# Routing layer 0's last batch inside layer 1's first scan, with experts at seven pieces per four states

**Trace summary.** The page is one execution under the profiler, slowest core; times in us unless marked ns, Lnnn a source line. Parts: engine busy times, 40 slices in busy tenths (PEclk is TensorE's granted clock), DMA queues, the critical chain, the costliest instruction groups (busy, mean ns, idle before and its releaser), DMA issues. The chain is left out here.

```text
span 2226.5 us, 18705 instructions
## 1 busy us (share of the span) xinstructions
PE 1926.7 (87%) x5143; PEld 881.5 (40%) x5143; DVE 1385.3 (62%) x1896; ACT 851.1 (38%) x1372; POOL 1051.2 (47%) x923
## 2 busy tenths in 40 slices
PE   8846778779788796589999994999999999999997
PEld 2211233334233242134444442545445555555553
DVE  6799999889889989678888886563311111111100
ACT  5746555546464543555655551110011111111111
POOL 0057776666676665777777775110651110111111
PEclk9968799899899998599999997899999999999999
DMA  5098300302303102558769666212656665666554
GB/s 198 25 310 193 151 10 13 149 15 78 121 13 118 48 10 113 189 212 310 282 221 353 237 217 226 72 57 86 215 161 183 183 181 165 170 186 173 181 164 150
DMA packets 102626, 341.64 MB, mean 153 GB/s; under 512 B 16944, under 2 KB 17968, under 8 KB 84480
## 3 DMA queue, kind: packets, MB, share of 16 engines
q1 hardware_dynamic: 89008, 312.09, 40.8%
q0 software_dynamic: 13520, 28.40, 5.8%
HBM read 276.53 MB, written 65.74 MB: 154 GB/s over the span
## 5 line engine op out<-in xcount | busy, mean ns | idle before, releaser
L608 POOL TENSOR_TENSOR work<-work,big 128x512 f32<-128x512 f32 x512 | 654.3, 1284 | 225.6 <-DVE bank L661 224.4
L511 PE MATMUL bank<-work,ident 128*128 128x512 f32 x936 | 530.8, 679 | 205.0 <-DVE work L641 165.6
L661 DVE TENSOR_TENSOR_SCAN bank<-bank,work 128x512 f32<-128x512 f32 x512 | 624.9, 1221 | 97.2 <-POOL work L608 49.7
L570 ACT ACTIVATE bank<-work,An 128x512 f32<-128x512 f32 x512 | 347.9, 690 | 322.6 <-DVE work L641 321.1
L511 PEld LDWEIGHTS bank<-work,ident 128*128 128x128 f32 x936 | 173.0, 208 | 509.7 <-DVE work L641 344.0
L641 DVE TENSOR_TENSOR work<-bank,big 128x512 f32<-128x512 f32 x512 | 343.9, 672 | 9.4 <-PE bank L511 9.2
L1717 PE MATMUL bank<-Y,big 128*128 128x512 f32 x528 | 257.9, 592 | 0.0
L1555 POOL DMA_INDIRECT out_rows<-Y,meta x39 | 61.3, 1571 | 374.1 <-ACT Y L1229 273.4
L1252 DVE SCALAR_TENSOR_TENSOR work<-work,bank 128x352 f32<-128x352 f32 (+1 forms) x62 | 35.9, 579 | 302.0 <-ACT work L1242 302.0
L1018 PE MATMUL bank<-W,work 128*128 128x512 f32 x384 | 191.7, 603 | 0.0
L1731 PE MATMUL bank<-big,W 128*128 128x512 f32 x352 | 168.3, 592 | 0.0
(11 more groups left out here) (248 smaller groups left out, 2367.1 us busy)
## 6 DMA issues: line engine op xcount, KB each, us to landing
big<-bc_d SPq DMA_DIRECT2D x64, 1024.0 KB, 6.7
work<-gate SPq DMA_DIRECT2D x39, 704.0 KB, 4.2
work<-up SPq DMA_DIRECT2D x39, 704.0 KB, 4.1
W<-gate SPq DMA_DIRECT2D x23, 1024.0 KB, 4.9
W<-up SPq DMA_DIRECT2D x23, 1024.0 KB, 5.1
W<-down SPq DMA_DIRECT2D x23, 1024.0 KB, 5.4
work<-down SPq DMA_DIRECT2D x39, 512.0 KB, 3.7
work<-xs_d SPq DMA_DIRECT2D x62, 256.0 KB, 4.8
```

What stands on the lines that cost most here:

```text
L511: nc.tensor.matmul(YS[:, :], ident[:, :], hC[ring(g * NS + u[0])], start=v == 0, stop=v == len(units[g]) - 1).then_inc(sum_done, 1)
L570: nc.scalar.activation(H[i % 4][:, :], delta[g % 2], ACT.Exp, scale=An[vb // B][:, g % NJ, i:i + 1]).then_inc(dA_done, 1)
L608: nc.gpsimd.tensor_tensor(dBu[i % 2], du[g % 2], Bb[:, i, :], ALU.mult).then_inc(dBu_done, 1)
L661: nc.vector.tensor_tensor_scan(H[i % 4][:, :], H[i % 4][:, :], dBu[i % 2], 0.0, ALU.mult, ALU.add).then_inc(scan_done, 1)
```

**Old kernel.**

| | before |
|---|---|
| time, median of 3 runs | 2226.2 us |
| profiled execution, span | 2226.5 us |
| TensorE busy | 1926.7 us (87%) |
| VectorE busy | 1385.3 us (62%) |
| GpSimd busy | 1051.2 us (47%) |
| ScalarE busy | 851.1 us (38%) |

**Computes.**

```python
def step(state, xs):                      # for both layers, 16 states, 512 channels
    d_t, B_t, C_t, u_t = xs
    dA = jnp.exp(d_t[..., None] * A)
    state = state * dA + (d_t * u_t)[..., None] * B_t[:, None, :]
    y_t = jnp.einsum('ben,bn->be', state, C_t)
    return (state, y_t)
...
# layer 0's feed-forward part, x of 2048 x 512
logits = x @ router_w
expert_idx = jnp.argmax(logits, axis=-1)
score = jax.nn.sigmoid(jnp.max(logits, axis=-1))
xs = x * score[:, None]
for e in range(n_experts):
    m = (expert_idx == e)[:, None]
    xe = jnp.where(m, xs, 0.0)
    h = jax.nn.silu(xe @ gate_w[e]) * (xe @ up_w[e])
    out = out + jnp.where(m, h @ down_w[e], 0.0)
shared = jax.nn.silu(x @ shared_gate_w) * (x @ shared_up_w) @ shared_down_w
...
x = x + mixer0(ctx, layernorm(x));  x = x + ffn0(layernorm(x))
x = x + mixer1(ctx, layernorm(x));  x = x + ffn1(layernorm(x))
```

**Change tried.** Everything of the last batch (`b == B`) gets places of its own. Its four tiles are normalised, transposed and multiplied by the router at states 13 to 23, ahead of the shared expert's pieces, into four buffers instead of two, and their logits are read at once at state 24. Its 64 shared-expert pieces stand at states 24 to 60 (before 15 to 51). The routing moves from states 51 to 62 of batch 4 to 18 to 35, the scatter from batch 5's state 0 to batch 4's state 38, and the experts' first piece from batch 5's state 24 to batch 4's state 61. Pieces then come at seven per four states instead of eight. The adding in pairs begins with batch 5 rather than one group later. The routing counts go to bank 7, not bank 5.

```diff
--- before.py
+++ after.py
@@ -868,7 +868,9 @@
 
 
 
-            START, END, FRAME, PIECES = 15, 51, 14, 64
+            START, FRAME, PIECES = 15, 14, 64
+            LAST_START, LAST_END = 24, 60
+            NORM, LOGITS_READ = (13, 15, 17, 19), 24
             ADD, ROUND = (8, 9, 11, 12), (7, 8, 10, 11)
 
             def __init__(self, w):
@@ -885,6 +887,8 @@
                 self.xn, self.xT, self.sg, self.hT = wk(12), [wk(13), wk(14)], wk(15), wk(16)
                 self.zth = self.xn
                 self.v = [wk(17), wk(18), wk(19), big[:, 2 * NS * L:2 * NS * L + 512]]
+                self.xT_last = [wk(13), wk(14), wk(17), wk(18)]
+                self.counted = sem("sh_counts_read")
 
             def past(self, eng, name, n):
                 eng.wait_ge(self.S[name], n + 1)
@@ -900,8 +904,9 @@
 
             def pieces(self, n, last):
 
-                span = (self.END if last else NJ * NS) - self.START
-                k = n - self.START
+                start = self.LAST_START if last else self.START
+                span = (self.LAST_END if last else NJ * NS) - start
+                k = n - start
                 return [divmod(p, self.FRAME) for p in range(k * self.PIECES // span, (k + 1) * self.PIECES // span)] if 0 <= k < span else []
 
             def step(self, name, eng, b, n):
@@ -952,16 +957,21 @@
                     if n == self.ADD[r]:
                         past(dve, "vtr_done", t0 + r + 1)
                         nc.vector.tensor_tensor(X[:, t0 + r, :], X[:, t0 + r, :], banks[r][:, :], ALU.add).then_inc(S["x_done"], 1)
-                if n == self.ADD[0] + 1:
-                    past(dve, "x_done", t0 + 1)
-                    self.bn(0, X[:, t0, :])
-                if n == self.ADD[0] + 2:
-                    past(dve, "st_done", t0 + 1)
-                    nc.vector.bn_aggr(mvr[:, 0, :], bst[:, 0, :]).then_inc(S["mv_done"], 1)
-                if n == self.ADD[0] + 5:
-                    self.norm(dve, b, t0, 0)
+                last = b == B
+                for r in range(NJ if last else 1):
+                    if n == self.ADD[r] + 1:
+                        past(dve, "x_done", t0 + r + 1)
+                        self.bn(r, X[:, t0 + r, :])
+                    if n == self.ADD[r] + 2:
+                        past(dve, "st_done", t0 + r + 1)
+                        nc.vector.bn_aggr(mvr[:, r, :], bst[:, r % 2, :]).then_inc(S["mv_done"], 1)
+                    if n == self.NORM[r]:
+                        self.norm(dve, b, t0, r)
+                if last and n == self.LOGITS_READ:
+                    past(dve, "lg_done", t0 + NJ)
+                    nc.vector.tensor_copy(lg[:, t0:t0 + NJ, 0:E], self.G[:, 0:NJ * E].rearrange("p (t e) -> p t e", t=NJ)).then_inc(S["lg_read"], 1)
                 for r, m in at:
-                    if r < NJ - 1:
+                    if r < NJ - 1 and not last:
                         if m == 0:
                             self.bn(r + 1, X[:, t0 + (r + 1), :])
                         if m == 2:
@@ -982,7 +992,7 @@
                             past(dve, "h1_done", t0 + r + 1)
                             past(dve, "u_done", t0 + r + 1)
                             nc.vector.scalar_tensor_tensor(self.sg, self.sg, 0.5, self.U[:, :], ALU.mult, ALU.mult).then_inc(S["h_done"], 1)
-                    if m == 1 and r:
+                    if m == 1 and r and not last:
                         past(dve, "lg_done", t0 + r)
                         nc.vector.tensor_copy(lg[:, t0 + (r - 1), 0:E], self.G[:, 0:E]).then_inc(S["lg_read"], 1)
 
@@ -1003,10 +1013,11 @@
                     else:
                         self.past(pool, "ve_done", t0 + r + 1)
                         nc.gpsimd.tensor_tensor(rstd[:, t0 + r, 0:1], ve[:, r:r + 1], powers[:, 1:2], ALU.pow).then_inc(self.S["rstd_done"], 1)
-                if n in (self.ADD[0] + 3, self.ADD[0] + 4):
-                    root(0, n == self.ADD[0] + 4)
+                for r in range(NJ if b == B else 1):
+                    if n in (self.ADD[r] + 3, self.ADD[r] + 4):
+                        root(r, n == self.ADD[r] + 4)
                 for r, m in at:
-                    if r < NJ - 1 and m in (2, 4):
+                    if r < NJ - 1 and m in (2, 4) and b != B:
                         root(r + 1, m == 4)
 
             def transpose(self, dst, src, done):
@@ -1031,11 +1042,23 @@
                         for j in range(NJ):
                             last = nc.tensor.transpose(dst[:, j * P:(j + 1) * P], self.v[j][:, r * P:(r + 1) * P], ident[:, :])
                         last.then_inc(S["vtr_done"], 1)
-                if n == self.START - 1:
-                    past(pe, "xn_done", t0 + 1)
-                    past(pe, "x_done", t0 + NJ)
-                    self.transpose(self.TB, self.xn, "xtr_done")
+                last = b == B
+                for r in range(NJ if last else 1):
+                    if n == self.NORM[r] + 1:
+                        past(pe, "xn_done", t0 + r + 1)
+                        if r == 0:
+                            past(pe, "x_done", t0 + NJ)
+                        if r >= 2:
+                            past(pe, "xT_done", t0 + r - 1)
+                        self.transpose(self.U if r % 2 else self.TB, self.xn, "xtr_done")
+                    if last and n == self.NORM[r] + 4:
+                        past(pe, "xT_done", t0 + r + 1)
+                        for c in range(DK):
+                            ins = nc.tensor.matmul(self.G[:, r * E:(r + 1) * E], self.xT_last[r][:, c * P:(c + 1) * P],
+                                                   rw[:, c * E:(c + 1) * E], start=c == 0, stop=c == DK - 1)
+                        ins.then_inc(S["lg_done"], 1)
                 for r, m in at:
+                    xT = self.xT_last[r % NJ] if last else self.xT[r % 2]
                     if m == 0 and r:
                         past(pe, "h_done", t0 + r)
                         self.transpose(self.U, self.sg, "htr_done")
@@ -1043,21 +1066,25 @@
                         if m == 1:
                             pe.wait_ge(self.w_in, 64)
                             past(pe, "xT_done", t0 + r + 1)
-                        if m == 1 and r:
+                        if m == 1 and last:
+                            past(pe, "lg_read", t0 + 1)
+                            if r:
+                                past(pe, "h1_done", t0 + r)
+                        elif m == 1 and r:
                             past(pe, "lg_read", t0 + r)
                         if 1 <= m <= 4:
-                            self.product(self.G, self.xT[r % 2], self.W0[0], m - 1, "g_done")
+                            self.product(self.G, xT, self.W0[0], m - 1, "g_done")
                         if m == 6 and r:
                             past(pe, "hT_done", t0 + r)
                         if 6 <= m <= 9:
-                            self.product(self.U, self.xT[r % 2], self.W0[1], m - 6, "u_done")
-                        if m == 11:
+                            self.product(self.U, xT, self.W0[1], m - 6, "u_done")
+                        if m == 11 and not last:
                             past(pe, "h1_done", t0 + r + 1)
                             for c in range(DK):
                                 last = nc.tensor.matmul(self.G[:, 0:E], self.xT[r % 2][:, c * P:(c + 1) * P],
                                                         rw[:, c * E:(c + 1) * E], start=c == 0, stop=c == DK - 1)
                             last.then_inc(S["lg_done"], 1)
-                    if m == 6 and r < NJ - 1:
+                    if m == 6 and r < NJ - 1 and not last:
                         past(pe, "xn_done", t0 + r + 2)
                         if r > 1:
                             past(pe, "added", t0 + r - 1)
@@ -1067,19 +1094,29 @@
                         if m == d0:
                             past(pe, "hT_done", t0 + r)
                             past(pe, "xT_done", t0 + min(r + 2, NJ))
+                            if last and r == 1:
+                                pe.wait_ge(self.counted, 1)
                             past(pe, "added", t0 + r - 1)
                         self.product(self.TB, self.hT, self.W0[2], m - d0, "d_done")
 
             def scalar(self, act, b, t0, n, at):
                 S, past = self.S, self.past
 
+                last = b == B
+
                 def copy_xT(r):
                     past(act, "xtr_done", t0 + r + 1)
-                    past(act, "lg_done", t0 + max(r - 1, 0))
-                    nc.scalar.copy(self.xT[r % 2], self.TB[:, :]).then_inc(S["xT_done"], 1)
-
-                if n == self.START + 1:
-                    copy_xT(0)
+                    if last:
+                        past(act, "lg_done", t0)
+                        past(act, "vtr_done", t0 + NJ)
+                        nc.scalar.copy(self.xT_last[r], (self.U if r % 2 else self.TB)[:, :]).then_inc(S["xT_done"], 1)
+                    else:
```

(34 more changed lines are left out.)

**Forecast.** The scan's second half was taken as bound by TensorE. 183 us to the experts' start plus 429 us for 195 states made 612 against 633 us, some 20 us less: 2206 us, range 2191 to 2225.

**Outcome.** The edit saved 0.66% of the run time.

The changed kernel takes 2213.28 us, the median of 4 runs (2211.55 to 2214.67), beside 2226.61 us for the kernel before (median of 4 runs, one more than above): ratio 0.9934, 95% interval 0.9921 to 0.9947. That is 13.3 us less. The profiled execution of the changed kernel is the longest of its four runs, 1.4 us above their median.

What follows compares the result with a forecast made beforehand.

Steps and rivals of the forecast that it cites:

- a state with pieces as bound by TensorE: Second half of the scan: TensorE busy 378.8 of 396 us, 2.36 us per state with two pieces.
- Its rival: 195 states: scan, VectorE and GpSimd wait in a ring at 2.36 us; 460 us, total about 2237 us; no separate chance.
- the price of the early start: From 720 us to the experts' start: 169 us plus 9 and 5 us estimated, so 183 us.
- 633 and 612 were forecast: Scan counted from 720 us: 633 us before, 183 plus 429 us after, some 20 us less.
- 9 us for routing and scatter beside the shared expert: Last batch's routing: not hidden whole, as VectorE is already busy 82.5 of 95 us there; 9 us, an estimate.
- the experts' wait for the shared expert's last sum: Experts' start: their first weights wait one or two states for that sum; 5 us, an estimate.
- the 169 us left for the rest: From 720 to 957 us: 237 us less 27 states at 2.5 us each, 68 us.
- All 195 were forecast at 2.2 us: States with 1.75 pieces: TensorE 2.15 us, VectorE about 2.0, taken as 2.2 us each, together 429 us.
- the sum: The forecast's addition over the scan from 720 us: 183 us plus 429 us, together 612 us.
- The price of a piece: Expert piece on TensorE: about 0.83 us, beside about 0.69 us per state for the identity product.

Runs made afterwards that it cites:

- the shifted kernel: Against the changed kernel, the experts' first piece at batch 5's state 0, three states later than batch 4's state 61; 2197.09 us, ratio 0.9864 (0.9848 to 0.9881).

**Why the prediction was right in direction and range, and too large in size.**

The main cause of the 13.3 us is that the same expert pieces (a piece is a fourteenth of an expert tile's work) are spread over 195 states of the scan instead of 168, which had to be made free by routing earlier. Neither half alone gains anything, as the runs show:

| | eight pieces per four states | seven pieces per four states |
|---|---|---|
| experts from batch 5, state 24 | the kernel before | ratio 1.0029 (1.0016 to 1.0041) |
| experts from batch 4, state 61 | ratio 1.0074 (1.0052 to 1.0095) | the change: 0.9934 (0.9921 to 0.9947) |

By the traces the early routing makes the first 61 states of layer 1's scan 23.1 us longer. The change gets back 8.3 us in the 27 states behind them and 29.2 us in the last 167. With eight pieces per four states from the early start these two parts gave back only 12.3 us (459.1 us instead of 471.4). With seven from the late start the states saved 33.3 us, and 36.8 us were added behind the scan.

- **What bounds the states.** The prediction took a state with pieces as bound by TensorE, so that fewer pieces make it shorter. Right: TensorE was busy 378.0 of 395.2 us there, and with seven pieces per four states a state went from 2.37 to 2.19 us. Its rival, that scan, VectorE and GpSimd hold a state at 2.36 us whatever the pieces, fell. But there is a floor, only lower: with the pieces packed at eight per four states from the early start, 19 states were left empty and still took 1.97 us each, VectorE busy 33.8 of 37.5 us, and the kernel was slower than before. The gain comes from filling every state to a little above that floor.
- **The step that failed is the price of the early start.** Counted from 720 us, as the prediction did, the scan took 632.9 us before and takes 619.1 us after, where 633 and 612 were forecast; so 7 of the 21 us were not there. The forecast allowed 9 us for routing and scatter beside the shared expert, and 5 us, also ahead of state 61, for the experts' wait for the shared expert's last sum: 183 us to state 61 of batch 4, where the experts begin. The trace has 185.2 us with none of that wait in it; beside the 169 us left for the rest, the 9 us were 16. (Of three other kernels with the same early routing one took 178.9 us for the first 61 states, beside 179.1 here, and two took 175.7 and 175.8, which makes it 13.) VectorE stood 6.2 us at an operation of the shared expert while TensorE did the routing's products, and the scan 9.6 us behind the scatter, whose last reads had waited 20.3 us in SyncE's queue.
- **The first states with pieces** are the other part of it. All 195 were forecast at 2.2 us, 429 us together; the trace has 433.9. The last 167 kept to it (366.0 us), but the first 27 took 67.9 us, 2.51 each. The wait for the shared expert's last sum fell here: the first tile's rows were read only behind it, ScalarE stood 11.3 us for them, and the scan 3.7 us. And TensorE waited 4.1 us for the second tile's weights, and VectorE 5.1 us for TensorE's sums behind that; for this the sum had nothing. In a kernel that differs from the change only in beginning the adding in pairs one group later, TensorE waited 0.2 us there, and the 27 states took 63.2 us.
- **The price of a piece** was taken as 0.83 us, by giving a whole state of 2.36 us to TensorE. Fourteen pieces behind the scan, with all their products, took 11.2 us of TensorE, 0.80 us per piece. A product of 512 columns takes 0.86 us (four in 3.43 us) at the full 2.4 GHz, which is 4 cycles per column. The Trainium skill, "FP8 and Floating Point Precision", section "TensorE Precision Notes", says that true FP32 takes four passes through the array; the trace agrees. By 0.80 us per piece a state comes to about 0.70 + 1.75 x 0.80 = 2.10 us of products (0.70 from 13 products of 0.86 us per 16 states), 33.5 us per 16 states. The changed kernel takes 35.3 us for them, so TensorE still waits in its steady part. That the state came out at the forecast 2.2 us is in part luck: a piece priced too high made up for a wait that was not forecast.

That last waiting can be seen. Idle time of TensorE ahead of the identity products in the last 167 states of the changed kernel (total us, times, longest), its weight loads and its products:
```profile
PEld bank L511 <- DVE work L641: 33.7, 40, 2.0
PE bank L511 <- DVE work L641: 11.1, 17, 1.2
```
and in the kernel whose first piece stands three states later:
```profile
PEld bank L511 <- DVE work L641: 9.1, 27, 2.0
PE bank L511 <- DVE work L641: 0.6, 1, 0.6
```
The products ask for VectorE's result before it is there, 11.1 us in one and 0.6 us in the other, with the same operations per state. Only the place of the tiles among the states differs. Two further kernels bear this out: with seven pieces per four states from the late start, where the tiles stand as in the shifted kernel, 16 states within a batch took 33.8 us, beside 33.9 in the shifted one; with the pairs one group later, where they stand as in the change, 35.3 us, as in the change. Which of the operations in a group of 16 states they collide with was not taken apart.

The kernel whose first piece stands three states later took 2197.1 us (ratio 0.9864, 0.9848 to 0.9881), 29.4 us less than the kernel before. Of the 16 us between it and the change, the traces put 6.7 us in the last 167 states and 3.8 us in the three states that hold no pieces there; 3.0 us is given back behind the scan, where five more pieces are left. The rest lies in states in which the kernel with the pairs one group later was as fast, so how much of it is the shift's stays open.

**What to carry to other kernels.**

When side work is laid into the steps of a loop, a step costs about the larger of the loop's own floor and the engine that does the side work; so spread the pieces until the loop's last step, and move the start and the rate together. Then try the phase: the same pieces, begun a few steps earlier or later, can wait for different things. Price the first steps of a new arrangement by themselves, as they hold waits that the steady ones don't have. And look at the order in the queue that issues transfers: a read behind a load that waits for the loop comes as late as the loop does.

**What the runs showed of the hardware that was not expected.**

The group of 16 states at a batch's start took 38.8 and 37.0 us in the kernel whose first piece stands three states later, and 37.2 and 36.7 us with seven pieces from the late start, while the groups within a batch took 33.7 to 33.9 us; in the changed kernel all of them took 35.3 us. What it is at a batch's start that costs was not taken apart. A state with no pieces at all took 1.97 us on average at a granted clock of 0.68 (a mean over stretches at either level), less than the mean state with pieces at 0.98 to 1.00 (2.15 to 2.41 us). And a transfer of 1024 KB, the second tile's first weights, took 14.0 us to land while the DMA engines were busy throughout (share 1.00, 416 GB/s from 920 to 930 us); the median of the 23 transfers of its kind is 5.1 us.
